# Order of the value products and the place of the transposed maxima in a fused attention and ternary feed-forward layer

**Profiler page.** One profiled execution on the slowest core, in us unless ns is written; L12 is line 12 of the kernel. 1 busy time (PEld: TensorE's weight loads), 2 busy tenths in 40 slices (PEclk: granted clock), 3 DMA queues, 4 the chain that ended last, 5 costly groups with the idle time before them and its releaser, 6 DMA issues.

```text
span 364.9 us, 6834 instructions
## 1 busy us (share of the span) xinstructions
PE 344.4 (94%) x2236; PEld 262.2 (72%) x2236; DVE 255.0 (70%) x896; ACT 202.4 (55%) x323; POOL 181.1 (50%) x266
## 2 busy tenths in 40 slices
PE   8998889999999979979999999999999999999992
PEld 5785556767776647756766688888888888878881
DVE  5847977888699786977556587786455455457876
ACT  5897858959587764875545534654345444321230
POOL 5478656947767574974547312390444433021011
PEclk9999999999999999999999999999999999999998
DMA  7959988493756759769002200232222001001111
GB/s 253 386 113 204 201 127 150 92 208 69 141 75 112 166 92 240 90 132 281 10 7 85 98 1 0 59 99 75 86 86 61 26 29 31 0 0 60 57 57 57
DMA packets 79983, 37.56 MB, mean 103 GB/s; under 512 B 68688, under 2 KB 73168, under 8 KB 79952
## 3 DMA queue, kind: packets, MB, share of 16 engines
q1 hardware_dynamic: 77072, 35.08, 42.0%
q10 hardware_dynamic: 2880, 2.10, 2.7%
HBM read 17.24 MB, written 2.10 MB: 53 GB/s over the span
## 4 chain that ended last, share of the span: by engine, by line
PE 76%; DVE 7%; POOL 6%; ACT 4%; issue 4%; DMA 2%; ACTq 1%; POOLq 0%; DVEq 0%
PE bank L976 8%; PE bank L977 7%; PE bank L978 7%; PE st_pair L977 5%; PE st_pair L978 5%; PE st_pair L976 5%; PE s_pair L976 5%; PE s_pair L978 5%; PE s_pair L977 5%; PE bank L1103 5%; DVE SM L765 3%; PE st_pair L1086 3%; PE bank L1214 3%; PE bank L1215 3%; DMA QT<-MT 2%
## 5 line engine op out<-in xcount | busy, mean ns | idle before, releaser
L765 DVE CUSTOM_DVE_ANT_0 SM<-s_pair,K 128x128 bf16<-128x128 f32 (+1 forms) x172 | 52.3, 351 | 21.1 <-PE s_pair L1071 20.6
L556 ACT ACTIVATE PTS<-st_pair 128x768 f32<-128x768 f32 x64 | 51.8, 809 | 26.1 <-PE st_pair L1087 25.2
L355 POOL TENSOR_TENSOR GL<-gu_raw,GH 128x256 fp32r<-128x256 f32 x44 | 32.3, 764 | 49.6 <-ACT GH L596 49.5
L402 POOL TENSOR_SCALAR_AFFINE_SELECT PTS<-PTS 128x512 f32<-128x512 f32 x64 | 41.0, 647 | 9.2 <-ACT PTS L556 9.1
L687 ACT ACTIVATE f_a<-f_c 128x512 f32<-128x512 f32 x22 | 13.9, 633 | 53.7 <-DVE f_c L901 53.7
L765 DVE CUSTOM_DVE_ANT_0 SM<-bank,K 128x128 bf16<-128x128 f32 x84 | 26.4, 351 | 10.7 <-PE bank L1071 10.6
L1086 PE MATMUL st_pair<-QT 113*128 113x256 bf16 x128 | 28.3, 274 | 4.5 <-ACT PTS L556 4.4
L384 POOL TENSOR_TENSOR RQ<-RQ,QS 128x256 f32<-128x256 f32 x32 | 22.9, 716 | 19.2 <-ACT QS L530 18.6
L363 POOL TENSOR_TENSOR DL<-wd_raw,DH 128x256 fp32r<-128x256 f32 (+1 forms) x22 | 19.1, 890 | 24.5 <-ACT DH L600 24.5
L976 PE MATMUL st_pair<-YH,GH 128*128 128x512 f32 x80 | 31.2, 390 | 0.0
L977 PE MATMUL st_pair<-YL,GH 128*128 128x512 f32 x80 | 31.1, 389 | 0.0
(11 more groups left out here) (154 smaller groups left out, 942.4 us busy)
## 6 DMA issues: line engine op xcount, KB each, us to landing
gu_raw<-wgu SPq DMA_DIRECT2D x11, 512.0 KB, 3.8
w_raw<-wqkvo SPq DMA_DIRECT2D x6, 512.0 KB, 8.9
wd_raw<-wd SPq DMA_DIRECT2D x11, 256.0 KB, 2.9
RES<-x SPq DMA_DIRECT2D x4, 512.0 KB, 5.6
out<-o SPq DMA_DIRECT2D x7, 256.0 KB, 2.0
XR<-xT SPq DMA_DIRECT2D x3, 512.0 KB, 5.1
w_raw<-wqkvo ACTq DMA_DIRECT2D x4, 256.0 KB, 4.6
QT<-QS SPq DMA_TRANSPOSE x64, 3.3
```

What stands on the lines that cost most here:

```text
L355: last = nc.gpsimd.tensor_tensor(GL[:, slot, cols], gu_raw[:, raw, cols], GH[:, slot, cols].bitcast(F32), ALU.subtract)
L402: nc.gpsimd.affine_select(own, own, [[0, 4], [1, P]], ALU.is_ge, zero, base=0, channel_multiplier=-1).then_inc(S["cut"], 1)
L556: nc.scalar.activation(PTS[:, r:r + 2, 0:SW], st_pair[:, :, 0:SW], ACT.Sigmoid, scale=-1.0).then_inc(S["pr"], 1)
L765: last = nc.vector.tensor_tensor_reduce(out=SM[:, (2 * p + half) % 3, cols], in0=bS[(2 * p + half) % 3][:, cols], in1=above, scale=1.0, sc ...
```

**Old kernel.**

| what | value |
|---|---|
| time, median of 3 runs | 368.16 us (366.96 to 368.69) |
| the profiled execution's own time | 366.66 us, span 364.9 us |
| PE (TensorE matmul) busy | 344.4 us, 94% |
| DVE (VectorE) busy | 255.0 us, 70% |
| ACT (ScalarE) busy | 202.4 us, 55% |
| POOL (GpSimd) busy | 181.1 us, 50% |

**Task.**

```
x: 4 x 256 x 512 f32;  H = 32 heads of D = 16;  INTER = 1376
q, k, v = x @ wq.T, x @ wk.T, x @ wv.T;  rotary embedding on q and k
scores  = q k^T / 4, causal mask;  probs = softmax(scores)
x = layernorm(x + (probs v) @ wo.T)
gate, up = (x/128) @ w_gate.T, (x/128) @ w_up.T
inter = int8(trunc(clip(silu(gate) * up * 128)))
x = layernorm(x + int8(trunc(clip(inter @ w_down.T * 128))))
```

**Patch.** The value products of an even step are issued after the dense products of that step instead of before them. The transposed maxima go into the spare 128 columns (384 to 511) of the two banks of the shifted scores instead of the upper half of bAV. The waits follow: the maxima wait for the exponentials that last read these banks (count "pr") instead of VectorE's transposition ("tt"); ScalarE copies the maxima after the shifted scores of the same step ("stt"); the next shifted scores, instead of the value products, wait for that copy ("mt_c").

```diff
@@ max_out (ScalarE)
                 wait(act, f"mq{g % 2}", 16 * (g // 2))
-                nc.scalar.activation(MT[0:2 * OCT, g % 2, :], bAV[0:2 * OCT, T:2 * T], ACT.Copy).then_inc(S["mt_c"], 1)
+                if 4 * g + LAG_M - LAG_ST >= 0:
+                    act.wait_ge(S["stt"], 4 * g + LAG_M - LAG_ST + 1)
+                nc.scalar.activation(MT[0:2 * OCT, g % 2, :].rearrange("p (t q) -> p t q", t=NT), st_pair[0:2 * OCT, :, SW:SW + P], ACT.Copy).then_inc(S["mt_c"], 1)
@@ maxima (TensorE)
                 pe.wait_ge(S["mp"], g + 1)
-                wait(pe, "tt", 2 * g - 2)
+                if g == 0:
+                    pe.wait_ge(S["rope"], 4 + NT)
+                wait(pe, "pr", 4 * g + LAG_M - LAG_ST)
                 for t in range(NT):
-                    last = nc.tensor.matmul(bAV[0:MCOLS, T + t * P:T + (t + 1) * P], MP[:, g % 2, t, :], identb[:, :], start=True, stop=True)
+                    last = nc.tensor.matmul(st_pair[0:MCOLS, t, SW:SW + P], MP[:, g % 2, t, :], identb[:, :], start=True, stop=True)
@@ shifted (TensorE)
                 wait(pe, "pr", p)
+                wait(pe, "mt_c", min((p + LAG_ST - 1 - LAG_M) // 4 + 1, NO))
@@ pv (TensorE)
                 wait(pe, "tt", q)
-                wait(pe, "mt_c", min((2 * q + LAG_PV - LAG_M) // 4 + 1, NO))
@@ the steps (TensorE)
                     shifted(g - LAG_ST)
-                if g >= LAG_PV and g % 2 == 0:
-                    pv((g - LAG_PV) // 2)
                 for item in DENSE:
                     k, n = g - item[4], item[5]
                     if item[4] >= 0 and 0 <= k < n:
                         for c in range(chunks(item) * k // n, chunks(item) * (k + 1) // n):
                             dense(item, c)
+                if g >= LAG_PV and g % 2 == 0:
+                    pv((g - LAG_PV) // 2)
```

**Forecast.** TensorE's matmuls were taken to bound the 73 attention steps. Waits gone, 2.4 us, less 0.7 for ScalarE's later read and 0.5 for VectorE's transposition, made 1.2 us off 368.2: 367.0 us, range 364.8 to 369.2.

**After the run.** Run time went up by 1.6%.

| what | before | after |
|---|---|---|
| time, median | 367.56 us (366.94 to 368.69, 4 runs) | 373.67 us (372.18 to 375.02, 4 runs) |
| ratio after to before | | 1.0158, 95% interval 1.0119 to 1.0197 |
| profiled execution, span | 366.66 us, 364.9 us | 375.02 us, 373.3 us |
| mean granted clock of TensorE (1 is 2.4 GHz) | 0.995 | 0.982 |

The page of the changed kernel: span, busy time, the granted clock in 40 slices, and the chain that ended last.

The account below looks back on a forecast made before the run.

Parts of the forecast that it names:

- the price of the later copy: Steps with maxima: exponentials come behind ScalarE's later read, which takes 0.36 us; two waits grow by it, 0.7 us lost.
- the maxima's wait of 1.1 us: TensorE's wait for VectorE's transposition before the maxima goes, as they leave the value products' bank; 1.1 us won.
- the shifted scores' wait of 4.4 us: TensorE's wait for the exponentials before the shifted scores, 4.4 us, is otherwise untouched.
- the cut gets more time: Value products behind even steps' dense products: of TensorE's 2.1 us wait for GpSimd's cut, about 1.3 us goes.
- The named risk: In odd steps VectorE's late transposition makes scores wait some 0.2 us, 371 us in all; slower by over 0.5%: 0.13.

**Why the prediction was wrong.**

The forecast was 367.0 us, 1.2 us faster; the measured time was 373.67 us, 6.1 us slower and outside the range up to 369.2 us.

**The main cause.** ScalarE's copy of the transposed maxima now waits for the shifted scores of its step and starts 0.4 us later, and with it the DMA that carries the maxima to the queries' rows. That DMA takes 2.4 to 6.2 us, and the shifted scores two steps on need it. With the DMA left out of both kernels the change cost 2.1 us (368.60 against 366.53 us); with it, 6.1 us. So about 4 us (3.4 us by the ratios) come by way of the DMA. The same wait added to the kernel before, with nothing else changed, cost 4.1 us (371.31 against 367.25 us; 3.4 us by the ratio), and 1.1 us when the DMA was left out (1.6 us by the ratios).

The later start is not all of it. The one DMA that took 2.6 us in the kernel before took 4.3 us at the same place of the changed kernel (117.70 us), and TensorE waited 1.18 us for it; had it taken 2.6 us again, it would have landed in time. With the late copy alone in the kernel before it took 4.3 us as well.

**Step that failed: the price of the later copy.** The prediction said that ScalarE may read the maxima only after the shifted scores, that the exponentials come behind that read, and that this loses 0.7 us. The delay was seen, and priced only by the exponentials; for them 0.7 us was not far off, as without the DMA the late copy cost 1.1 us. What else hangs on the copy was left out: the DMA, about 4 us in the whole change. The trace before had the warning: the chain that ended last already ran through that DMA at one place.

```profile
168.90 6.09 DMA QT<-MT
```

In the chain of the changed kernel it stands for 4.32 us at 117.70 and for 6.17 us at 177.26.

```profile
117.70 4.32 DMA QT<-MT
```

**Step that failed: the maxima's wait of 1.1 us was to go, and the shifted scores' wait of 4.4 us to stay.** The wait of the maxima for VectorE's transposition did go. But the banks of the shifted scores have readers of their own. The maxima waited 3.1 us for the exponentials in three places and the shifted scores another 3.0 us, together 6.1 us, where the shifted scores alone had waited 4.4 us. And the very first maxima waited until VectorE had rotated projections that are parked in these banks:

```profile
38.49 0.27 PE L1057 MATMUL st_pair<-identb,MP 128*72 128x128 bf16 x2 [1.09 <-DVE RQ L755]
...
39.20 0.73 ACTq L548 DMA_DIRECT2D QT<-MT  x1
```

That put their DMA at 39.20 us instead of 37.44 us. With the first maxima left in the old bank the changed kernel took 372.27 us instead of 373.67 us, a difference that the intervals (1.0077 to 1.0159 and 1.0119 to 1.0197 of the kernel before) do not separate.

**Step that held by its number and failed in its place: the cut gets more time.** The value products' wait for it fell from 2.1 to 0.7 us, the 1.3 us forecast nearly to the tenth. But the largest piece, 1.09 us at 161.86, was to shrink to 0.4 us of idle time. The dense work that moved ahead of the value products had a wait of its own: a transpose stood 1.58 us because ScalarE had still to empty its bank. A dense product later waited 0.9 us for VectorE's split, where the longest such wait before was 0.2 us. These two waits took back what the cut had given.

**The named risk did not come.** It was that VectorE gets late by the transposition in each odd step and the scores wait for it, 371 us. The scores waited 1.0 us for VectorE's maxima in all steps, against 2.1 us before. The 371 us does not follow from the prediction's own terms either: 368.2 - 2.4 + 0.7 + 32 x 0.2 is 372.9 us. That a time above the range was named there is no hit, since the mechanism was another.

**The low clock is part of the loss, but filling the idle time did not win it back.** TensorE's granted clock fell to half (1.2 GHz) behind idle pieces near 37 and 137 us. Windows of the changed kernel, with busy time of the engines (TensorE first), then granted clock, DMA share and GB/s:

```profile
38.00:42.00 4.00, 3.51 (x13) 2.58 (x14) 3.43 (x19) 1.95 (x3) 1.75 (x3) 0.58 1.12 213
132.00:138.00 6.00, 3.02 (x30) 1.51 (x29) 5.84 (x30) 3.96 (x7) 4.11 (x7) 0.97 0.46 87
138.00:144.00 6.00, 5.73 (x22) 4.35 (x23) 1.56 (x9) 2.00 (x4) 3.21 (x6) 0.50 1.05 156
```

From the shifted scores at 138.46 to the scores at 145.37 it took 6.9 us, where the kernel before took 4.2 us for the same work. The stretch near 40 us cost about 1.4 us by the same comparison, an estimate: 4.4 us from the first maxima on, against 4.3 us less a wait of 1.3 us. Both together (4.1 us) and the 4.4 us by which TensorE's waits grew (14.8 against 10.4 us) come to 8.5 us, where the two profiled spans differ by 8.4 us. Still, with matmuls of no use filling the idle pieces, the clock stayed full in both places and the kernel took 373.62 us: part came back as a wait of 2.05 us for the DMA of the maxima, and another low stretch came at 48 to 51 us.

**What stays open.** The direct waits for the DMA make 1.8 us in the trace of the changed kernel, 2.5 us if a wait of 0.7 us without a named releaser at 43.92 us, 4.7 us after the first DMA, is one too. How the rest of the 4 us splits between delays passed on and low clock was not measured. Leaving the DMA out also takes 1 MB of traffic away, and the kernel before gained 0.7 us by it. Without the DMA the changed kernel kept its idle piece of 2.2 us but had the full clock behind it, so part of what went with the DMA is low clock that did not come, and why it did not is open. Nor was it tried what makes some of these DMAs take 4 to 6 us. The traces show only that the DMA engines were busier during the one that grew (share 1.01 against 0.74), and that the longest, 6.1 and 6.2 us, is the same one in both kernels, issued right behind loads of weights.

The Trainium skill, "PSUM — Partial Sum Buffer", section on bank collisions, tells why the late wait can't simply be dropped: two engines must not be in one bank's same 32-partition quadrant at once, and the maxima and their copy now share banks with the shifted scores. No run here shows such a collision.

**What to carry to other kernels.**

Before a copy is made to wait longer, follow everything that hangs on it, up to the last consumer: a delay that the next instruction on the engine hides can still push a DMA whose landing decides two steps later. When data move to another bank, list all that this bank holds in the whole run, its guests at the start too, and every wait that it brings to reader and writer. When work moves ahead to cover a wait, look at what that work itself waits for. And where filling idle time brings the clock back but not the time, look at the wait ahead before blaming the clock.

**What was not expected of the hardware.**

A DMA of the same 64 KB, from MT to the queries' rows, took between 2.4 and 6.2 us to land. Started at another moment of the same work, it can take longer: the same one took 2.6 us in the kernel before and 4.3 us both in the changed kernel and with the late copy alone. Delaying the copy by 0.4 us in the kernel before cost 4.1 us by the medians over 16 such DMAs, 1.1 us of it without any DMA.

The low clock does not follow from the length of one wait. A wait of 1.5 us near 47 us left the clock full in the kernel before, and in the kernel with the late copy the clock was 0.55 right behind it. A piece of 2.2 us near 137 us was followed by half the clock in the changed kernel, and by the full one, near 133 us, in the same kernel without the DMA; in the 6 us up to either piece's end TensorE had been busy for about 3.0 us.
